# Corner factors of a two-layer kernel computed inside the second layer's first image, whose stages are loaded into a free buffer

### What is the reference?

```python
x = x + _L0_conv_ref(_gn(x), ...)     # linear attention and layer norm over channels
x = x + _L1_conv_ref(_gn(x), ..., 8)

def _L1_conv_ref(x, A_kernel, B_kernel, gate_A_kernel, gate_B_kernel, W_out, b_out, T):
    # *_f: the 7x7 kernels of each channel, placed circularly in 128x128, and their FFT
    gate_A = jax.nn.sigmoid(ifft_real(gA_f[None] * x_f))     # circular 7x7 convolutions
    gate_B = jax.nn.sigmoid(ifft_real(gB_f[None] * x_f))
    a_spatial = ifft_real(jnp.broadcast_to(A_f[None], (B, H, W, C)))   # zero but on 7x7 pixels
    b_spatial = ifft_real(B_f[None] * x_f)
    a_t = a_spatial * gate_A
    b_t = b_spatial * gate_B
    # T = 8 equal steps of h = sigmoid(-a_t) * h + sigmoid(a_t) * (softplus(b_t) + 1e-6)
    ...
    h_final = jnp.exp(log_h[-1])
    return h_final @ W_out + b_out
```

### Which lines change?

`corner_block` shrinks to `norm_block`, which computes and stores the norm rows alone. The windows, the taps and the rest move into `layer1`. The token buffers lie in `hT`, the windows and factors in `res`, the turned tokens in `psH`, `psO` and `psC[2]`, all of which are free until later. The sixteen stages of image 0 get a place each in `xhl[1]`, which stands free until the stages of image 1 are written to it.

```diff
-        tok = sb("tok", [P, 2, 2, C])
-        win = sb("win", [C, WIN, WIN, IMGS])
...
         @block.sync
         def _(sp):
-            sp.dma_start(ka[:], kA).then_inc(s_const, 16)
-            sp.dma_start(kga[:], kGA).then_inc(s_const, 16)
-            for pair in range(IMGS // 2):
...
             sp.wait_ge(s_rows, 2)
             sp.dma_start(norm_d, rows[:]).then_inc(s_rout, 16)
-            sp.wait_ge(s_factors, 1)
-            sp.dma_start(corner_d.rearrange("i c e -> c i e"), factors[:]).then_inc(s_rout, 16)
-            sp.wait_ge(s_rout, 32)
+            sp.wait_ge(s_rout, 16)
...
+        early_stage = xhl[1][:].rearrange("p k a m e -> p (k a m e)").bitcast(F32)
+
+        def stage_of(n, st):
+            if isinstance(n, int) and n == 0:
+                return early_stage[:, st * NP_ * C:(st + 1) * NP_ * C].rearrange("p (b c) -> p b c", c=C)
+            return stage[st % STG][:]
...
+            def load_tokens(i):
+                k = i % TOK
+                if i >= TOK:
+                    sp.wait_ge(s_win[k], i // TOK * 4)
+                im = x1_d[i]
+                for a, r, nr in ((0, HT - HW_, HW_), (1, 0, KS)):
+                    at = 0
+                    for _, c0, nj in PIECES:
+                        sp.dma_start(tok[at:at + nr * nj, k, a, :], im[r:r + nr, c0:c0 + nj, :]
+                                     ).then_inc(s_tok[k], 16)
+                        at += nr * nj
...
+            load_nrow(0)
+            for st in range(4):
+                load_stage(0, st)
+            for dst, src in ((w[:], w_out1), (bias, b_out1.partition_broadcast(1)),
+                             (bl, b_ln.rearrange("c o -> o c"))):
+                sp.dma_start(dst, src).then_inc(s_const, 16)
+            sp.dma_start(ka, kA).then_inc(s_taps, 16)
+            sp.dma_start(kga, kGA).then_inc(s_taps, 16)
+            for st in range(4, NST):
+                load_stage(0, st)
+                if st % 4 == 0:
+                    load_tokens(st // 4 - 1)
             sp.wait_ge(s_chain, 9)
             for i in range(3):
                 sp.dma_start(bias_k[i:i + 1, 0, :], bias3[:, i, :]).then_inc(s_bias_k, 16)
-            load_nrow(0)
-            for st in range(NST):
-                load_stage(0, st)
-                if st == STG:
-                    for blk in range(WR):
-                        load_wide(0, blk)
-                    for blk in range(NR):
-                        load_narrow(0, blk)
+            for blk in range(WR):
+                load_wide(0, blk)
+            for blk in range(NR):
+                load_narrow(0, blk)
+            for i in range(3, IMGS):
+                load_tokens(i)
             image(0, 0, True, False, True)
+            sp.wait_ge(s_factors, 1)
+            sp.dma_start(corner_d.rearrange("i c e -> c i e"), factors).then_inc(s_cout, 16)
+            sp.wait_ge(s_cout, 16)
...
         @block.tensor
         def _(pe):
+            for i in range(IMGS):
+                k = i % TOK
+                pe.wait_ge(s_tok[k], i // TOK * 64 + 64)
+                if i >= TOK:
+                    pe.wait_ge(s_win[k], i // TOK * 4)
+                nc.tensor.transpose(psT(k)[:, 0, 0:LO], tok[0:LO, k, 0, :], ident[0:LO, 0:LO])
+                nc.tensor.transpose(psT(k)[:, 1, 0:HI], tok[0:HI, k, 1, :], ident[0:HI, 0:HI]).then_inc(s_turned[k], 1)
...
+            for k in range(TOK):
+                pe.wait_ge(s_win[k], 4 * (IMGS // TOK))
             image(0, 0, True, False, True)
...
+            def window(i):
+                k = i % TOK
+                act.wait_ge(s_turned[k], i // TOK + 1)
+                for half_, rows_, nr in ((0, slice(0, HW_), HW_), (1, slice(HW_, WIN), KS)):
+                    at = 0
+                    for col, _, ncol in PIECES:
+                        src = psT(k)[:, half_, at:at + nr * ncol].rearrange("p (r c) -> p r c", c=ncol)
+                        nc.scalar.activation(win[:, rows_, col:col + ncol, i], src, ACT.Identity,
+                                             bias=shift2[:, i:i + 1], scale=scale2[:, i:i + 1]).then_inc(s_win[k], 1)
+                        at += nr * ncol
+
             for st in range(NST):
                 high_stage(0, 0, st, False)
+                if st >= 4:
+                    window(st - 4)
+            for i in range(NST - 4, IMGS):
+                window(i)
             image(0, 0, True, False, True)
...
+                    if not has_out and has_stage:
+                        if TAP0 <= s < TAP0 + TAPS:
+                            tap(s - TAP0)
+                        if s == TAP0 + TAPS + 1:
+                            amplitude()
+                        if TAP0 + TAPS + 3 <= s < TAP0 + TAPS + 6:
+                            power(s - TAP0 - TAPS - 3)
```

More of the change, by code:

```diff
@@ L95, in build @@
         ident = keep("ident", [P, P])
+        scale2 = keep("scale2", [P, IMGS])
+        shift2 = keep("shift2", [P, IMGS])
         with ExitStack() as early:
@@ L101, in build @@
             bln_col = hold("bln_col", [P, 1])
-            scale2 = hold("scale2", [P, IMGS])
-            shift2 = hold("shift2", [P, IMGS])
             sums2 = hold("sums2", [P, 2, IMGS])
@@ L107, in build @@
             layer0(nc, x, w_qkv, w_out0, b_out0, g_ln, head_d, x1_d, x1s_d, x1e_d, ident, group, sums2)
-            corner_block(nc, kA, kGA, x1_d, norm_d, corner_d, ident, group, bln_col, sums2, scale2, shift2)
-        layer1(nc, w_out1, b_out1, b_ln, x1_d, x1s_d, x1e_d, wide_d, narrow_d, norm_d, corner_d, ident, out)
+            norm_block(nc, norm_d, ident, group, bln_col, sums2, scale2, shift2)
+        layer1(nc, w_out1, b_out1, b_ln, kA, kGA, x1_d, x1s_d, x1e_d, wide_d, narrow_d, norm_d, corner_d, ident,
+               scale2, shift2, out)
 class Tally:
@@ L825, in _, with norm_block @@
             all_images(pool, image)
[L828 to L833, removed]
+def norm_block(nc, norm_d, ident, group, bln_col, sums2, scale2, shift2):
     with ExitStack() as ctx:
@@ L855, in corner_block @@
         psR = ps("psR", [P, 2, 128])
-        psT = [ps(f"psTok{k}", [P, 2, P]) for k in range(2)]
-        s_const = sem("c_const")
         s_chain = sem("c_chain")
@@ L864, in corner_block @@
         s_rout = sem("c_rows_out")
[L865 to L870, removed]
         block = ctx.enter_context(nc.Block())
@@ L907, in _ @@
             nc.tensor.transpose(psR[0:IMGS, 1, :], shift2[:], ident[:]).then_inc(s_rows, 1)
[L908 to L937, removed]
         @block.vector
@@ L957, in _, with layer1 @@
             nc.vector.tensor_copy(rows[:], psR[0:IMGS, :, :]).then_inc(s_rows, 1)
[L959 to L992, removed]
+def layer1(nc, w_out1, b_out1, b_ln, kA, kGA, x1_d, x1s_d, x1e_d, wide_d, narrow_d, norm_d, corner_d, ident,
+           scale2, shift2, out):
     MB = (NQ + 1) * NP_
@@ L1001, in layer1 @@
     OP = BR * BC_
+    TOK = 4
+    TAP0 = 6
+    HW_ = KS - 1
+    WIN = 2 * HW_ + 1
+    LO, HI = HW_ * WIN, (HW_ + 1) * WIN
+    PIECES = [(0, WD - HW_, HW_), (HW_, 0, KS)]
     with ExitStack() as ctx:
@@ L1031, in layer1 @@
         s_st = [sem(f"d_stage{k}") for k in range(STG)]
+        s_first = [sem(f"d_first_stage{st}") for st in range(NST)]
+        s_taps = sem("d_corner_taps")
+        s_tok = [sem(f"d_token{k}") for k in range(TOK)]
+        s_turned = [sem(f"d_token_turned{k}") for k in range(TOK)]
+        s_win = [sem(f"d_window{k}") for k in range(TOK)]
+        s_gate = sem("d_corner_gate")
+        s_sig = sem("d_corner_sigmoids")
+        s_poly = sem("d_corner_powers")
+        s_factors = sem("d_corner_ready")
+        s_cout = sem("d_corner_stored")
         s_turn = sem("d_stage_begun")
@@ L1060, in layer1, with psT @@
         bias3 = uflat.bitcast(BF16)[0:1, 4 * C:7 * C].rearrange("p (a c) -> p a c", a=3)
+        early_stage = xhl[1][:].rearrange("p k a m e -> p (k a m e)").bitcast(F32)
[3 more added lines that the diff above has]
+            return stage[st % STG][:]
+        resf = res[:].rearrange("p r f -> p (r f)")
+        NW, NF = WIN * WIN * IMGS, TAPS * IMGS
+        win = resf[:, 0:NW].rearrange("p (a b i) -> p a b i", a=WIN, b=WIN)
+        gatef = resf[:, NW:NW + NF]
+        gate_view = gatef.rearrange("p (a f) -> p a f", a=KS)
+        ka = resf[:, NW + NF:NW + NF + TAPS]
+        kga = resf[:, NW + NF + TAPS:NW + NF + 2 * TAPS]
+        cpow, corner, cp1 = (resf[:, z * NF:(z + 1) * NF] for z in range(3))
+        factors = gatef.rearrange("p (i e) -> p i e", e=TAPS)
+        tok = hT[:].rearrange("p a f -> p (a f)").rearrange("p (k a c) -> p k a c", k=TOK, a=2)
+        def psT(k):
+            return (psH[:], psO[:].rearrange("p (s c) -> p s c", c=C),
+                    psC[2][:, 0:2].rearrange("p c v m -> p (c v) m"),
+                    psC[2][:, 2:4].rearrange("p c v m -> p (c v) m"))[k]
         FIX = {HT - 3 + y - (NP_ - 1) * BR if y < 3 else y - 3: (NP_ - 1 if y < 3 else 0, y) for y in range(KS)}
@@ L1081, in half_of, with rows_of @@
```

(71 more changed lines are left out.)

### What did one profiled run look like?

The page is one execution under the profiler, slowest core; times in us unless marked ns, Lnnn a source line. Parts: engine busy times, 40 slices in busy tenths (PEclk is TensorE's granted clock), DMA queues, the critical chain, the costliest instruction groups (busy, mean ns, idle before and its releaser), DMA issues. The chain is left out here.

```text
span 6842.0 us, 144256 instructions
## 1 busy us (share of the span) xinstructions
PE 5753.7 (84%) x51796; PEld 5258.0 (77%) x51796; DVE 4470.7 (65%) x5284; ACT 3642.4 (53%) x4872; POOL 4085.1 (60%) x3608
## 2 busy tenths in 40 slices
PE   5799999999999999999972178888888888888887
PEld 5678888888888888888862167787887777777887
DVE  6367777777777777777753556566666666666654
ACT  5655555555555555555421255555555555555554
POOL 0146666666666666666672486676666666666751
PEclk8899999999999999999996589999999999999999
DMA  5356676666677666676662479999999999999987
GB/s 131 120 165 204 203 213 208 205 200 207 202 211 212 196 208 198 209 213 203 178 170 80 107 196 255 247 260 250 258 259 249 258 244 248 249 250 245 260 238 217
DMA packets 1239334, 1441.35 MB, mean 211 GB/s; under 512 B 142960, under 2 KB 1025396, under 8 KB 1238516
## 3 DMA queue, kind: packets, MB, share of 16 engines
q1 hardware_dynamic: 1238516, 1431.07, 74.4%
HBM read 999.09 MB, written 431.64 MB: 209 GB/s over the span
## 5 line engine op out<-in xcount | busy, mean ns | idle before, releaser
L1283 PE MATMUL psC<-wide,xhl 128*128 128x256 bf16 x6144 | 1043.9, 280 | 208.3 <-DVE xhl L1452 180.4
L1220 POOL TENSOR_TENSOR stage<-stage,nrow 128x1024 f32<-128x1024 f32 x256 | 656.6, 2565 | 620.5 <-DMA stage<-x_by_block_row 609.5
L1280 PE MATMUL psC<-wide,xhl 128*128 128x192 bf16 x6144 | 867.5, 251 | 0.0
L1237 POOL COPY down<-xhl 48x448 f32<-48x448 f32 x512 | 534.1, 1043 | 489.1 <-PE psC L1289 423.8
L812 POOL TENSOR_TENSOR y<-y,grow 128x1024 f32<-128x1024 f32 x256 | 603.9, 2359 | 323.7 <-DVE y L656 323.7
L1283 PEld LDWEIGHTS psC<-wide,xhl 128*128 128x128 bf16 x6144 | 594.3, 116 | 220.3 <-issue 202.6
L1457 DVE SCALAR_TENSOR_TENSOR xhl<-xhl,psC 128x512 f32<-128x512 f32 x512 | 348.8, 682 | 546.7 <-ACT xhl L1372 546.4
L823 POOL TENSOR_TENSOR q<-q,qinv 128x1024 f32<-128x1024 f32 x256 | 490.0, 1914 | 306.1 <-DVE qinv L730 306.1
L1372 ACT ACTIVATE xhl<-psC 128x512 f32<-128x512 f32 x512 | 304.9, 599 | 659.1 <-PE psC L1289 657.6
L1280 PEld LDWEIGHTS psC<-wide,xhl 128*128 128x128 bf16 x6144 | 641.9, 115 | 14.6
L656 DVE TENSOR_TENSOR y<-psProj,rstd 128x1024 f32<-128x1024 f32 x256 | 313.5, 1225 | 516.0 <-POOL rstd L804 516.0
(11 more groups left out here) (167 smaller groups left out, 14351.6 us busy)
## 6 DMA issues: line engine op xcount, KB each, us to landing
wide<-toeplitz_wide SPq DMA_DIRECT2D x1024, 140.0 KB, 4.5
xa<-in_x SPq DMA_DIRECT2D x256, 512.0 KB, 4.7
xb<-in_x SPq DMA_DIRECT2D x256, 512.0 KB, 3.8
xc<-in_x SPq DMA_DIRECT2D x256, 512.0 KB, 5.7
x_rows<-xc SPq DMA_DIRECT2D x256, 512.0 KB
res<-x_rows SPq DMA_DIRECT2D x256, 512.0 KB, 7.6
out<-res SPq DMA_DIRECT2D x256, 512.0 KB, 6.7
stage<-x_by_block_row SPq DMA_DIRECT2D x240, 512.0 KB, 7.1
```

Of the source, the lines that this page charges most:

```text
L1220: nc.gpsimd.tensor_tensor(v, v, nrow[:, 0:1, :].to_broadcast([P, NP_, C]), ALU.mult).then_inc(s_scaled, 1)
L1237: nc.gpsimd.tensor_copy(dst[lo, :, :, 0:last], src[lo, :, 0:NQ, CW:])
L1280: nc.tensor.matmul(dst[:, :, :, 2:], lhs, tab[:, :, 32 + part * 12:44 + part * 12], start=False, stop=False)
L1283: nc.tensor.matmul(dst, lhs, tab[:, :, part * 16:part * 16 + 16], start=(n == 0), stop=False)
```

### How long did it take before?

| what | value |
|---|---|
| time, median of 3 runs | 6821.59 us (6814.34 to 6832.48) |
| the profiled execution's own time | 6843.83 us |
| its span in the trace | 6842.0 us |
| PE busy, share of the span | 5753.7 us, 84% |
| DVE busy | 4470.7 us, 65% |
| ACT busy | 3642.4 us, 53% |
| POOL busy | 4085.1 us, 60% |
| POOL scale of a stage (L1220), 256 of them, mean | 2565 ns |
| DVE shift of a stage (L1441), 256 of them, mean | 1380 ns |
| DVE low part of a stage (L1446), 27 between 3660 and 4000 us, mean | 1494 ns |
| ACT windows (L928), all 64 | 20.2 us |
| idle of PE ahead of the first convolution (L1283), waiting for L1452 | 180.4 us |

### Did it help?

The kernel now needs 1.6% less time.

| | before | after |
|---|---|---|
| median | 6825.60 us (4 runs, 6814.34 to 6832.48) | 6718.89 us (4 runs, 6715.15 to 6729.93) |
| ratio | | 0.9844, 95% interval 0.9828 to 0.9859 |
| profiled execution | 6843.83 us, span 6842.0 us | 6717.27 us, span 6715.5 us |
| mean granted clock of TensorE | 0.948 | 0.960 |

What follows compares the result with a forecast made beforehand. Between the layers a serial hand-over, not an engine, was taken to bound the kernel. From 6821.6 us, minus 113 for the path, minus 12 for the start-up, plus 30 for the first image: 6727 us, range 6697 to 6765.

Steps and rivals of the forecast that it cites:

- about 113 us from this: Between the layers: windows, taps, sigmoids and powers leave the path, so VectorE begins the second layer about 113 us earlier.
- the old gap behind the factors, 8.6 us: Between the layers: storing the norm rows and changing block still cost an estimated 8.6 us, the gap seen after the factors.
- 95 us from the second layer's first memset to the first matmul: Second layer's start-up: 95 us instead of 107 to the first convolution, another 12 us gained.
- GpSimd would run ahead and be through in 42 us: Start-up: with stages loaded at once, GpSimd does not wait and finishes its sixteen scales after about 42 us.
- some 7 stages would go at the old pace and 9 at 3.5 us: Start-up: 7 stages at the old 5.4 us and 9 at about 3.5, some 70 us instead of 87.
- the convolution would wait about 10 us for ScalarE's last windows: End of the start-up: ScalarE's last four windows come after the last stage and hold the convolution about 10 us.
- charged 30 us: First image: 59 us of work added to VectorE's 71 free will not fill every gap; half, 30 us, is lost.
- the image to be about 170 us long: First image of the second layer: about 170 us long, with 71 us free on VectorE.
- its worst case: No gain: 60 us of VectorE work lengthen the first image, windows give back 50, late tables and store 20; about 6827 us.

### Why was the prediction right, and where its terms were off?

**The main cause is that the corner work left the path between the layers.** Before, VectorE began the second layer 122.2 us after the norm rows were ready; after, 3.5 us. The prediction expected about 113 us from this and got 118.7. It had charged the old gap behind the factors, 8.6 us, for the store and the change of block; with the small store of the norm rows it was 3.1. With the early loads alone, and the corner work left where it was, the kernel took 6814.99 us against 6826.73. With the corner work moved and the stages in their ring of three buffers it took 6721.94 us, as the whole change did (6718.89 and 6723.56 on different occasions). So moving the corner work is what makes the change, and a place of its own for each of the sixteen stages is worth nothing beside it that these runs can measure. The kernel with the ring still loads its first stages ahead of VectorE's constants; what that new order is worth beside the move was not tried. Order and places together are worth 12 us on the kernel before.

**The start-up was nearly right in sum and wrong in its parts.** The prediction expected 95 us from the second layer's first memset to the first matmul, where it had been 107; it was 98.8 (3670.20 to 3769.03). It said that GpSimd would run ahead and be through in 42 us (43.9 measured), that some 7 stages would go at the old pace and 9 at 3.5 us, 70 us in all (4 at 6.6 us and 12 at 3.5, 68 us), and that the convolution would wait about 10 us for ScalarE's last windows (6.1 us from the end of the last copy to the first matmul). What it did not have stands ahead of the first stage, 24.0 us in place of 19.6. VectorE waits 4.6 us for the bias row, now loaded behind four stages. Then GpSimd, running ahead, slows VectorE: the chain of bias constants on one partition took 12.3 us where it had taken 1.7.

The early loads alone, on the kernel before, show the same slow constants and the same 68.0 us of stages in place of 86.5. From the memset to the first product (VectorE's first work on a convolved block) they took 98.5 us in place of 113.3; the changed kernel took 103.8, as its convolution also waits for the windows. With the stages in a ring of three buffers GpSimd paused after three, the constants took 4.4 us and the first stage came 11 us sooner after the memset, but the stages took 73.6 us; the first product came 4 us sooner.

**The cost in the first image was underrated, and its main reason was missing.** The prediction charged 30 us, half of the added VectorE work, for gaps that would not be filled between waits. It also took the image to be about 170 us long. From its first product to its last clamp (VectorE's last work on it) the image was 153.2 us and grew to 190.4, by 37.2. VectorE had next to no gaps left in its middle, 59.8 of 60 us busy. The reason is that VectorE and GpSimd stretch each other. The 48 taps, 1.04 us each when no GpSimd work ran beside them, took 1.41 us each. GpSimd's same 144 instructions took 172 us with the taps and 140 with the taps left out (its spans are rough). With as much VectorE work as the taps, 53.0 us, that reads one input from PSUM instead of SBUF, they took 125 us and the image 170.6; with the taps left out the image took 159.4. So of the 37 us, 20 are this mutual blocking, 11 plain load, and 6 the sigmoids, powers and what else moved.

The Trainium skill, page "SBUF — State Buffer", section "Who interferes with whom", states that a VectorE instruction with two SBUF inputs contends with a GpSimd instruction that reads SBUF, and that the shared port pair is an exclusive lock. The traces agree: a shift of 1.2 us takes 3.4 beside GpSimd's 2.3 us scale, and the product with one input in PSUM stays at 0.68 us. The same section of the Trainium skill states that copies and casts can contend too, in their two-port modes, where whoever issues first has the pair for the whole instruction; the cast of one partition went from 0.21 to 2.25 us here.

**The interleaving still pays.** With all taps, sigmoids and powers ahead of the first image the kernel took 6745.39 us against 6723.56 for the changed kernel beside it. Of some 61 us of such work, about 22 are hidden in the end (16 at the end of the first image in the traces).

**A wait was left out of the sum.** The prediction named the factors' store only in its worst case. It sits between the first and the second image in SyncE's queue: SyncE waited 6.9 us for the factors and the store took 7.3, and for 14.9 us no load was issued. The chain of waits goes through it. A cost does not show, though: from the last clamp of the first image to that of the second the changed kernel's two traces have 178.1 and 180.5 us, the kernel before 179.7. No run took the store away.

**About 16 us of the gain are not explained, and the close hit is in part luck.** At the last clamp of the first image the traces account for 118.7 + 9.5 - 37.2 = 91.0 us, where the prediction had 95; the medians differ by 106.7. With the measured terms the prediction's own sum would have said 6731 us, 12 above the 6718.89 measured. Its errors, 6 us too little for the path and 7 too little for the first image, nearly cancel.

Behind that clamp all these kernels issue the same instructions, yet the traces took 2790 us (before), 2774 (no taps), 2768 (taps from PSUM), 2762 (early loads alone), 2756 (ring), 2751 and 2741 (the change, twice) and 2749 (taps ahead). The mean granted clock of TensorE there was 0.96 in the longest and 0.98 in the shortest, where 1 is the 2.4 GHz level and the other level is 1.2 GHz. One kernel's own runs differ by 12 to 44 us, so a single trace cannot tell a property of the kernel from scatter.

The medians hint at more. The stretch from the norm rows to that clamp hardly varies (297.6 and 298.4 us in the two traces of the change). Taken off each median it leaves, as an estimate, 6437 us for the rest of the kernel before, 6435 without taps, 6437 with taps from PSUM, 6441 with the early loads alone and 6431 with the taps ahead; but 6429 with the ring and 6421 and 6425 with the change. The last three are the ones whose first image takes 190 us. So the later images, or the clock granted in them, may gain from a slow first image, and the 16 us may belong to the change. That would also be why the kernels with a quicker first image gave part of their gain back: without the taps the image was 31 us shorter and the kernel 16. Medians of four runs do not settle this, and it stays open.

### What carries over to other kernels?

Work that all engines wait for between two stages can be worth moving into the next stage even when the engine that takes it over becomes full there: here 119 us left the path and 37 came back. Before moving elementwise work on VectorE beside a busy GpSimd, price it at its length beside GpSimd (here 1.41 us for 1.04), add what GpSimd loses, and see whether one input can be read from PSUM; here that shortened the image by 20 us, though the kernel's own time by no more than its scatter. When half of a change merely lets one engine run ahead, time it alone: here it sped up the stages and slowed what stood ahead of them.

### What did the runs show of the hardware?

- Very short VectorE instructions suffer most: casts of 128 elements on one partition took 2.25 us beside GpSimd's scales and 0.21 us without them, about the length of one scale (2.3 us) each.
- The stages of the start-up show the same blocking: four took 6.6 us each while GpSimd ran and twelve 3.5 us when it was done, in the changed kernel and with the early loads alone.
- Behind the first image the same instructions took 2741 to 2790 us, so they varied by nearly 2% between traces, along with a granted clock of 0.98 to 0.96.
